# Causal attention inside a transformer layer: head pairs on the 64-row halves of the PE array, and the causal mask of the row maxima added by TensorE

**Trace summary.** How to read it: one execution, slowest core, us unless ns; L and a number is a source line. 1 busy time by engine, 2 the same in 40 slices (tenths; PEclk the granted TensorE clock), 3 DMA queues, 4 the chain that set the end, 5 groups by cost and what they waited for, 6 DMA issues and landing times. The chain is left out here.

```text
span 1330.6 us, 26776 instructions
## 1 busy us (share of the span) xinstructions
PE 1227.3 (92%) x6992; PEld 884.2 (66%) x6992; DVE 837.8 (63%) x2229; ACT 586.1 (44%) x1200; POOL 517.5 (39%) x1057
## 2 busy tenths in 40 slices
PE   5899999999975999999999999999978999999998
PEld 4787887887874555555555455555535888888887
DVE  6567666766656877777777777777713445434441
ACT  4233333333321266666656556666644223333322
POOL 2464565555454122222222222222233355444433
PEclk9999999999996699999999989989978999999999
DMA  5013403312337112322222222232021212122000
GB/s 178 20 45 127 143 32 110 142 62 80 126 127 223 35 39 74 73 73 74 72 72 73 72 74 73 73 73 73 10 71 44 64 32 63 63 63 63 32 16 16
DMA packets 85657, 98.94 MB, mean 74 GB/s; under 512 B 16428, under 2 KB 52012, under 8 KB 85576
## 3 DMA queue, kind: packets, MB, share of 16 engines
q1 hardware_dynamic: 85576, 98.08, 24.5%
HBM read 59.48 MB, written 38.03 MB: 73 GB/s over the span
## 5 line engine op out<-in xcount | busy, mean ns | idle before, releaser
L1101 ACT ACTIVATE prob<-ps 128x512 f32<-128x512 f32 (+5 forms) x768 | 327.7, 501 | 209.3 <-PE ps L1035 208.0
L556 DVE CUSTOM_DVE_ANT_0 junk<-ps,causal_s 128x256 f32<-128x256 f32 (+3 forms) x512 | 253.1, 504 | 96.8 <-PE ps L535 88.2
L1035 PE MATMUL ps<-qst,kst 97*128 97x512 f32 (+9 forms) x768 | 291.4, 397 | 11.6 <-ACT prob L1101 8.2
L1168 POOL TENSOR_SCALAR_AFFINE_SELECT prob<-prob 128x128 f32<-128x128 f32 x512 | 148.7, 292 | 392.5 <-ACT prob L1101 387.2
L535 PE MATMUL ps<-kst,qst 96*128 96x512 f32 (+2 forms) x768 | 279.5, 387 | 17.9 <-DVE part_max L556 6.4
L1035 PEld LDWEIGHTS ps<-qst,kst 97*128 97x128 f32 (+1 forms) x768 | 146.5, 193 | 167.3 <-ACT prob L1101 128.2
L267 POOL TENSOR_TENSOR hl<-hid,hh 128x512 fp32r<-128x512 f32 x128 | 167.8, 1321 | 221.2 <-ACT hh L221 220.2
L183 PE MATMUL ps<-xh,w_h 128*128 128x512 f32 x512 | 206.2, 403 | 12.4 <-DVE hid L245 8.7
L184 PE MATMUL ps<-xl,w_h 128*128 128x512 f32 x512 | 204.5, 399 | 0.0
L185 PE MATMUL ps<-xh,w_l 128*128 128x512 f32 x512 | 204.2, 399 | 0.0
L535 PEld LDWEIGHTS ps<-kst,qst 96*128 96x128 f32 x768 | 151.9, 200 | 61.8 <-DVE part_max L556 23.2
(11 more groups left out here) (101 smaller groups left out, 1446.2 us busy)
## 6 DMA issues: line engine op xcount, KB each, us to landing
qst<-qk_scratch SPq DMA_DIRECT2D x96, 128.0 KB, 2.8
kst<-qk_scratch SPq DMA_DIRECT2D x192, 64.0 KB
qk_scratch<-rope_h SPq DMA_DIRECT2D x32, 256.0 KB, 2.1
qk_scratch<-rope_l SPq DMA_DIRECT2D x32, 256.0 KB, 2.0
v_scratch<-vaug SPq DMA_DIRECT2D x8, 1024.0 KB, 4.5
vq<-v_scratch SPq DMA_DIRECT2D x16, 512.0 KB, 4.2
xin<-x SPq DMA_DIRECT2D x8, 512.0 KB, 3.9
x_scratch<-xo SPq DMA_DIRECT2D x8, 512.0 KB, 3.3
```

What stands on the lines that cost most here:

```text
L556: dve.tensor_tensor_reduce(junk[:, ring, 0:keys], ps[:, bank, 0:keys], causal_s[:, CH - keys:CH], 1.0, -3e38, ALU.add, ALU.max, to).then_i ...
L1035: pe.matmul(ps[:, KEYED + at % 3, 0:cols], lhs, qst[a][h // 2][0:rows_used, s0:s0 + cols], start=True, stop=True).then_inc(keyed_ready, 1)
L1101: act.activation(prob[:, 4 * (step % 2) + h, b * cols:(b + 1) * cols], ps[:, KEYED + at % 3, skip:skip + cols], ACT.Exp, scale=SCALE)\
L1168: pool.affine_select(out=block_, in_=block_, compare_op=ALU.is_ge, fill=0.0, base=0, pattern=[[1, P]], channel_multiplier=-1).then_inc(mas ...
```

**Starting point.**

| | before |
|---|---|
| time, median of three | 1332.43 us |
| span of the profiled execution | 1330.6 us |
| PE busy | 1227.3 us (92%) |
| weight loads busy (overlap PE) | 884.2 us (66%) |
| VectorE busy | 837.8 us (63%) |
| ScalarE busy | 586.1 us (44%) |
| GpSimd busy | 517.5 us (39%) |
| first-pass score matmuls (line 535) | 768, mean 387 ns |
| keyed matmuls (line 1035) | 768, mean 397 ns |
| value matmuls (line 1051) | 1536, mean 505 ns |

**Task.**

```python
x = x + 0.5 * ffn(layernorm(x))              # silu(x W1) * (x W3), Walsh-Hadamard, W2
# attention on layernorm(x), B, S, E = 4, 1024, 256; H, D = 16, 16
q, k, v = ...                                # projections with bias; q and k rotated
scores = einsum('bshd,bthd->bhst', q, k) / sqrt(D)
scores = where(causal, -inf, scores)
attn = softmax(scores, axis=-1)
x = x + (einsum('bhst,bthd->bshd', attn, v).reshape(B, S, E) @ Wo + bo)
x = x + 0.5 * ffn(layernorm(x))
```

**Change tried.** The three 16-row parts of one head now take 48 rows of one half of the array: head 0 of a pair starts at row 0, head 1 at row 64, without zero rows. Each piece is two matmuls, one for each head, into two neighbouring banks; one VectorE maximum reads both. On a piece with the diagonal four further TensorE matmuls of 64 rows and 128 columns (identity times mask, two turns for each head) add the mask in PSUM, and VectorE takes a plain maximum. There are 24 pieces to a quad instead of 48, and two turns instead of four, in a ring of two bank pairs. The second pass goes over the queries in two halves of 512, in 12 steps; it has one accumulator bank instead of two, the values follow two steps behind instead of one, and the keyed ring of three banks is filled two at a time. GpSimd masks two heads in one instruction and no longer clears the key tiles. The attention loops are written out.

```diff
+        SCORE, KEYED, ATT = 0, 4, 7
...
         PIECES = []
         for i in range(NB):
             w = P * (i + 1)
             if w <= CH:
...
+                PIECES.append((i, 0, w, True))
                 first = 384 if w == 640 else CH
-                PIECES.append((i, 0, first, first, False))
-                PIECES.append((i, first, w - first, max(w - first, 256), True))
-        NP = len(PIECES)
...
+        NPAIR = 2
+
+        ITEMS = []
+        for q in range(QUADS):
+            for g in range(NPAIR):
+                for k in range(NPIECE):
+                    if k == 2 and (q or g):
+                        ITEMS.append(("turn", q - 1 + g, 1 - g, 0))
+                    ITEMS.append(("piece", q, g, k))
+        ITEMS.append(("turn", QUADS - 1, 1, 0))
...
+        STEPS = [(0, i) for i in range(4)] + [(1, i) for i in (0, 4, 1, 5, 2, 6, 3, 7)]
+        NSTEP = len(STEPS)
+        LAG = 2
...
+        def width(s):
+            half, i = STEPS[s]
+            return CH - max(0, i - 4 * half) * P
+
+        DIAGONAL = [i >= 4 * half for half, i in STEPS]
...
+            prob = sb("prob", [P, 3, 4, CH], F32, scope)
...
+            def pe_item(pe, n):
+                kind, q, g, k = ITEMS[n]
+                a, bank = q % 3, SCORE + 2 * (n % 2)
+                if kind == "piece" and g == 0 and k == 0:
+                    pe.wait_ge(q_loaded[a], 16 * 12 * (q // 3 + 1))
+                    pe.wait_ge(k_loaded[a], 16 * (12 * (q // 3 + 1) + 4))
+                if n > 1:
+                    pe.wait_ge(max_ready, n - 1)
                 if kind == "turn":
...
+                    pe.wait_ge(row_max_ready, NPAIR * q + g + 1)
+                    pe.transpose(ps[0:2 * NB, bank, 0:P], part_max[:, g, 0:2 * NB],
+                                 ident[:]).then_inc(score_ready, 1)
+                    return
+                i, t0, keys, diagonal = PIECES[k]
+                cols = max(keys, 256)
+                for hh in range(2):
+                    rows = slice(HALF * hh, HALF * hh + ROWS)
+                    ins = pe.matmul(ps[:, bank + hh, 0:cols], qst[a][g][rows, i * P:(i + 1) * P],
+                                    kst[a][g][rows, t0:t0 + cols], start=True, stop=not diagonal)
+                if diagonal:
+                    if n == 0:
+                        pe.wait_ge(mask_ready, 1)
+
+                    for turn in range(2):
+                        for hh in range(2):
+                            rows = slice(HALF * hh, HALF * hh + HALF)
+                            ins = pe.matmul(ps[:, bank + hh, keys - P:keys], causal_r[rows, 0, turn, :], causal_r[rows, 1, turn, :],
+                                            start=False, stop=(turn == 1))
+                ins.then_inc(score_ready, 1)
...
+            def dve_item(dve, n):
+                kind, q, g, k = ITEMS[n]
+                bank = SCORE + 2 * (n % 2)
+                dve.wait_ge(score_ready, n + 1)
...
-                    dve.tensor_tensor_reduce(junk[:, ring, 0:keys], ps[:, bank, 0:keys], causal_s[:, CH - keys:CH],
-                                             1.0, -3e38, ALU.add, ALU.max, to).then_inc(max_ready, 1)
-                    dve.tensor_reduce(to, ps[:, bank, 0:keys], AX.X, ALU.max).then_inc(max_ready, 1)
...
+                i, _, keys, diagonal = PIECES[k]
+                column, step = (i, NB) if i < 4 or not diagonal else (2 * NB + i - 4, 4)
+                ins = dve.tensor_reduce(part_max[:, g, column:column + step + 1:step], ps[:, bank:bank + 2, 0:keys],
+                                        AX.X, ALU.max)
+                ins.then_inc(max_ready, 1)
...
+                    def keyed(q, s, g):
+                        a, (half, i) = q % 3, STEPS[s]
+                        if s == 0:
+                            pe.wait_ge(negmax_loaded[g], 32 * (q + 1))
+                        at = NSTEP * 4 * q + 4 * s + 2 * g
+                        if at > 1:
+                            pe.wait_ge(prob_ready, at - 1)
+                        w = width(s)
+                        cols = max(w, 256)
+                        s0 = CH * (half + 1) - cols
+                        for hh in range(2):
+                            rows = slice(HALF * hh, HALF * hh + ROWS + 1)
+                            pe.matmul(ps[:, KEYED + (at + hh) % 3, 0:cols], kst[a][g][rows, i * P:(i + 1) * P],
+                                      qst[a][g][rows, s0:s0 + cols], start=True, stop=True).then_inc(keyed_ready, 1)
...
+                        pe.wait_ge(prob_ready, 4 * (NSTEP * q + s + 1))
+                        if DIAGONAL[s]:
+                            pe.wait_ge(masked_ready, NMASK * q + MASKS_BEFORE[s + 1])
+                        first = i == 0
+                        if first and 2 * q + half:
+
+                            pe.wait_ge(att_ready, 2 * q + half)
+                        for h in range(4):
+                            ins = pe.matmul(ps[32 * h:32 * h + 32, ATT, CH - width(s):CH], vq[a][:, i, h, :],
+                                            prob[:, s % 3, h, 0:width(s)], start=first, stop=(s in LAST_STEP),
+                                            tile_position=(0, 32 * h))
+                        ins.then_inc(pv_ready, 1)
...
+                            for g in range(NPAIR):
+                                keyed(q, s, g)
+                                for n in range(cuts[NPAIR * s + g], cuts[NPAIR * s + g + 1]):
+                                    pe_item(pe, n)
+                            if s >= LAG:
+                                values(q, s - LAG)
...
+                        if h == 0 and NSTEP * q + s > 2:
+                            act.wait_ge(pv_ready, NSTEP * q + s - 2)
+                        w = width(s)
+                        skip = max(w, 256) - w
+                        at = 4 * (NSTEP * q + s) + h
+                        act.wait_ge(keyed_ready, at + 1)
+                        act.activation(prob[:, s % 3, h, 0:w], ps[:, KEYED + at % 3, skip:skip + w], ACT.Exp, scale=SCALE)\
+                           .then_inc(prob_ready, 1)
...
+    mask = np.where(np.arange(P)[None, :] > np.arange(P)[:, None], NEG, 0.0).astype(np.float32)
+    causal = np.stack([np.eye(P, dtype=np.float32), mask]).reshape(2, 2, P // 2, P).transpose(2, 0, 1, 3)
+    causal = np.ascontiguousarray(np.concatenate([causal, causal]))
```

More of the change, by code:

```diff
@@ L42 @@
 NEG = -1e38
+NPIECE = 12
 SCALE = float(DH) ** -0.5
@@ L359, in build_program @@
[L359 to L368, removed]
+                PIECES.append((i, 0, first, False))
+                PIECES.append((i, first, w - first, True))
+        NPAIR = 2
+        ITEMS = []
@@ new lines, in build_program @@
+        for q in range(QUADS):
[5 more added lines that the diff above has]
+        ITEMS.append(("turn", QUADS - 1, 1, 0))
+        FIRST_OF = [ITEMS.index(("piece", q, 0, 0)) for q in range(QUADS)]
+        TURN_AT = {(q, g): n for n, (kind, q, g, _) in enumerate(ITEMS) if kind == "turn"}
+        STEPS = [(0, i) for i in range(4)] + [(1, i) for i in (0, 4, 1, 5, 2, 6, 3, 7)]
@@ new lines, in build_program, with items_after @@
+        NSTEP = len(STEPS)
[4 more added lines that the diff above has]
+        DIAGONAL = [i >= 4 * half for half, i in STEPS]
+        MASKS_BEFORE = [NPAIR * sum(DIAGONAL[:s]) for s in range(NSTEP + 1)]
+        NMASK = MASKS_BEFORE[NSTEP]
+        LAST_STEP = (3, NSTEP - 1)
+        AHEAD = 5
+        def items_after(q):
+            start = min(len(ITEMS), FIRST_OF[q + 1] + AHEAD) if q + 1 < QUADS else len(ITEMS)
+            end = min(len(ITEMS), FIRST_OF[q + 2] + AHEAD) if q + 2 < QUADS else len(ITEMS)
+            total, at, cuts = 2 * sum(width(s) for s in range(NSTEP)), 0, [start]
+            for s in range(NSTEP):
+                for _ in range(NPAIR):
+                    at += width(s)
+                    cuts.append(start + (end - start) * at // total)
+            return cuts
@@ L369, in build_program @@
         qst, kst, vq = [None] * 3, [None] * 3, [None] * 3
         with ExitStack() as scope:
[L371 to L375, removed]
+            for a in (1, 2, 0):
+                qst[a] = [sb(f"qst{a}{g}", [P, S], F32R, scope) for g in range(NPAIR)]
+                kst[a] = [sb(f"kst{a}{g}", [P, S], F32R, scope) for g in range(NPAIR)]
@@ L482, in reciprocal, with load_ones @@
                 dve.reciprocal(rec[:], sums[:]).then_inc(rec_ready, 1)
[L486 to L497, removed]
+            def load_ones(sp, a):
+                for g in range(NPAIR):
+                    for hh in range(2):
+                        r = HALF * hh + ROWS
+                        sp.dma_start(kst[a][g][r:r + 1, :].bitcast(F32), ones_d[:]).then_inc(k_loaded[a], 16)
@@ L499, in load_quad @@
             def load_quad(sp, q, a):
                 b, u = q // 4, q % 4
[L502 to L514, removed]
+                for g in range(NPAIR):
+                    for hh in range(2):
```

(196 more changed lines are left out.)

153 lines of the change are left out of this document (47 added, 106 removed).

**Effect.** The kernel now needs 7.8% more time.

The changed kernel takes 1438.54 us (median of three, 1428.34 to 1444.65), 1.078 times the time before (95% interval 1.0713 to 1.0848): about 106 us slower.

What follows compares the result with a forecast made beforehand. No engine alone was taken to bound attention, but TensorE's order, held up by rings of PSUM banks. A quad of 29 to 30 us, 5 less, over some 15.5 quads saves about 77 us: 1255 us, between 1185 and 1390.

Steps and rivals of the forecast that it cites:

- the two heads would run side by side on the row halves: Attention scores: two heads on the two row halves run together, so 17.5 us of score and keyed columns become about 9.
- VectorE would come to 23 or 24 us a quad and ScalarE stay at 21: Attention quad: VectorE, from about 26 us, loses the masked form and half its instructions; ScalarE's exponentials stay at 21 us.
- TensorE would come to 22 to 25 us a quad: Attention quad: TensorE's 27 us fall as paired heads save time, while 64 mask matmuls give back 3 to 6 us.
- a quad would take 29 to 30 us, 5 less than before: Attention quad: three engines near 23 us still wait for each other; 29 to 30 us expected, against about 34.8 before.
- the waits between the engines: Attention: with keyed banks taken two at a time from a ring of three, engines still wait; part of the 8 us.
- may lose its clock more often: Attention: a less busy TensorE may get half its clock more often; no size of its own, within the 8 us kept.
- most of 8 us a quad: Attention quad before: 8 of 34.8 us were engine waits and half-clock stretches; most of this was kept in the forecast.
- The strongest way to the other side: Attention: halves do not overlap, mask matmuls run in line, TensorE needs 38 us or more a quad; about 1400 us; slower 0.28.

**Why the prediction was wrong.**

**The main cause.** The changed kernel is 106 us slower because TensorE is granted 1.2 instead of 2.4 GHz for much of attention. A quad is the work on four heads, one of 16. With the same matmuls it takes 34.4 us where the granted clock is 1.00 and 44.5 us where its mean is 0.65. Over fourteen quads the changed kernel took 575.7 us and lost 94 us against its own full-clock pace; the kernel before took 481.6 us and lost 14 us. So the clock makes 80 of the 94 us between them. The rest is one us a quad, because the changed kernel is slower at the full clock too (34.4 against 33.4 us). The last quad and what follows it cost 27 us more; there the clock stood near half as well (0.50 in three stretches of 10 us between 1080 and 1130 us).

**Why the clock fell.** The change replaces a matmul of 96 rows by two of 48 that run together: as many rows in use for half as long, with more waiting behind them. The runs show that rows and work move the clock, in both directions. The kernel before, with 48 rows in place of 96 to 98 and its instructions, columns and waits kept, fell from 0.97 to 0.52 and to 1638.8 us although TensorE's records filled 98 to 99% of the time. The changed kernel with 63 and 64 rows in place of 48 and 49 rose from 0.77 to 0.85 and won 21 us. With the mask matmuls taken out, less work, it fell to 0.60 and lost 45 us. With every score matmul of the first pass issued twice it rose to 0.86 and lost only 11 us. The Trainium skill, page "TensorE: Matmul & The Clock Gate", Part 1, says that the gate follows how busy the engine has been recently. The run with 98 to 99% of the time in records at half the clock does not agree with that if busy is read as time in which a matmul runs.

How the clock loss divides between fewer rows, shorter work and pauses was not settled: neither filled rows nor doubled scores brought the clock above 0.86. Nor does the work just before decide it alone. In two quads of the changed kernel TensorE did nearly the same work for 15 us from the rise of the clock on; behind it the clock fell in one and stayed in the other, and stayed for the next three quads (stretch, length, busy us and instructions of PE, weight loads, VectorE, ScalarE, GpSimd; granted clock; DMA):

```profile
662.73:677.73 15.00, 12.36 (x113) 6.84 (x115) 9.45 (x12) 9.06 (x23) 3.31 (x9) 0.96 0.01 2
677.73:692.73 15.00, 14.14 (x85) 7.49 (x83) 6.09 (x9) 6.18 (x15) 2.41 (x6) 0.50 0.33 89
...
796.13:811.13 15.00, 12.28 (x115) 6.76 (x117) 9.45 (x12) 9.05 (x23) 3.29 (x9) 0.99 0.01 2
811.13:826.13 15.00, 12.17 (x117) 6.58 (x113) 9.71 (x14) 9.94 (x23) 2.83 (x7) 1.00 0.29 81
```

What tips it between the two is open.

**What the prediction said, step by step.**

- That the two heads would run side by side on the row halves: right. Two matmuls of 512 columns, one for each head, take 0.24 us together, as long as one took before.
- That VectorE would come to 23 or 24 us a quad and ScalarE stay at 21: right, 23.25 and 21.7 us.
- That TensorE would come to 22 to 25 us a quad, counted from one start to the next: at the upper end. An estimate from the distances in the changed kernel's timeline gives 8.9 us for the pairs, 9.6 for the values, 4.3 for the mask matmuls (16 times 0.27 us) and 2.4 us that the count left out: the 24 keyed pairs of a quad follow a wait, values or mask matmuls, and take about 0.1 us more than a pair behind a pair. That is about 25 us. The records, which last longer than these distances, show TensorE busy for 28.3 us of a full-clock quad after and 32.5 us before.
- That a quad would take 29 to 30 us, 5 less than before: this step failed, in two terms. The first is the waits between the engines. At the full clock the quad takes 34.4 us, not 29 to 30. What TensorE's records cover fell by 4.3 us, but the time without any matmul rose from 0.8 to 6.1 us. One quad of the kernel before and one of the changed kernel at the full clock:

```profile
798.45:831.80 33.35, 32.54 (x196) 17.68 (x196) 26.40 (x89) 21.24 (x51) 9.31 (x32) 1.00 0.28 73
...
845.29:879.66 34.37, 28.26 (x260) 14.68 (x262) 23.25 (x29) 21.71 (x52) 6.54 (x16) 1.00 0.26 72
```

  In the second the chain between the two engines is seen in the waits (engine and line, waited for, us, times, longest):

```profile
PEld ps L1042 <- ACT prob L1089: 13.5, 20, 0.8
ACT prob L1089 <- PE ps L1042: 12.0, 16, 1.6
```

  Weight loads of keyed matmuls (the scores of the second pass) waited 13.5 us for exponentials, and ScalarE 12.0 us for keyed scores: keyed banks are taken two at a time from three. So the gain went into this mutual wait; that is read from the trace, not shown by a run.
- The second term is the clock. The prediction said that a less busy TensorE "may lose its clock more often": it named the cause and gave it no price of its own. The sum only carried over most of 8 us a quad that it had put down to waits and half-clock stretches of the kernel before, where the clock took 1 us a quad (14 us in fourteen). In the changed kernel it took 6.7 us a quad (94 us in fourteen), and with the 34.4 us this makes the 41.1 us measured. The kernel before already had the price in its trace:

```profile
764.59 0.44 PE L535 MATMUL ps<-kst,qst 96*128 96x384 f32 x1 [1.68 <-DVE negmax L549]
...
760.22:798.45 38.23, 35.48 (x196) 19.40 (x196) 26.54 (x89) 21.77 (x52) 9.31 (x32) 0.91 0.24 65
```

  In this quad TensorE paused for 1.68 us, its clock stood at 0.50 from 767.5 to 770 us, and the quad took 38.2 us instead of 33.4.
- The strongest way to the other side was put in halves that do not overlap and mask matmuls in line, at about 1400 us. The time was near, the mechanism wrong: the halves overlap, and without the mask matmuls the kernel is slower (1483.9 us).

**What to carry to other kernels.**

When a change packs TensorE's work into less time or fewer rows, forecast it at both clocks: here one quad cost 34.4 or 44.5 us by the clock alone. Where the engines wait for each other, saved TensorE time can turn into waiting, as 5 us a quad did here, and then the clock can be lost as well. Look in the trace before for places where the clock already falls, read what one of them costs (here about 5 us), and put that into the sum as a term of its own.

**What the runs showed of the hardware that was not expected.**

- The rows of a matmul weigh on the clock: cutting 96 to 98 rows to 48, with columns, order and waits in place, took the clock from 0.97 to 0.52 and the kernel from 1333.2 to 1638.8 us.
- Taking work out of TensorE can lengthen a kernel: with 1024 small mask matmuls fewer the clock fell from 0.77 to 0.60 and the kernel was 45 us slower.
- A full record of TensorE is no sign of a full clock: with a filler matmul ahead of each keyed pair, 99.3 us of 100 were covered by matmuls at a granted clock of 0.59.
- The same work can keep either level: for 15 us two quads ran alike, then one fell to 0.50 and the other stayed at 1.00.
